# Two accumulator copies instead of four in a decoder layer with 64 experts

## The diff under test

There are two copies. Block b adds to copy b mod 2 and waits for the add of block b - 2. Copy 0 is no longer filled with zeros: SyncE stores `share` into it, four tiles at a time, as the shared network's rows come. The end reads both copies with eight DMAs into a region that holds all tiles; TensorE sums two parts for each tile, two tiles to a PSUM bank. The Newton chain for the norm runs twice, for ten tiles and for six, and VectorE writes the last two output tiles.

```diff
-        acc_d = nc.dram_tensor("acc_d", [XS * (T + P), D], F32, kind="Internal").ap()
+        acc_d = nc.dram_tensor("acc_d", [AC * (T + P), D], F32, kind="Internal").ap()    # AC = 2
...
+HALVES = ((0, 10, 10), (10, 14, 16))
+READS = ((0, 2), (2, 6), (6, 10), (10, 16))
...
-            for j in range(XS * (T + P) // P):
+            for j in range(T // P, AC * (T + P) // P):
                 sp.dma_start(acc_d[j * P:(j + 1) * P, :], pad[:, 0:D]).then_inc(pads, 16)
...
+            def set_rows(n):
+                sp.wait_ge(sd_ev, 2 * n + 2)
+                tiles4 = slice(n * GROUP, (n + 1) * GROUP)
+                sp.dma_start(set_at[:, tiles4, :], share[:, tiles4, :]).then_inc(ac_set, 16)
+
             for i in range(2, NT):
                 key_tile(i, i % 2)
+                if i == 12:
+                    set_rows(0)
+            set_rows(1)
...
+            for c, (lo, hi) in enumerate(READS):
+                for copy in range(AC):
+                    rows = slice(copy * (T + P) + lo * P, copy * (T + P) + hi * P)
+                    sp.dma_start(accl[:, copy, lo:hi, :], acc_d[rows, :].rearrange("(i p) d -> p i d", p=P)).then_inc(ac_in[c], 16)
...
+            pool.wait_ge(ac_set, 64)
+
             def add_block(n, q):
 
                 pool.wait_ge(b_y, n * XS + q + 1)
-                wait(pool, added[q], n * 16)
+                before = (q - AC) % XS
+                wait(pool, added[before], n * 16 if q < AC else n * 16 + 16)
...
+                pe.wait_ge(ac_in[c], 16 * AC)
+                for i in range(lo, hi):
+                    for copy in range(AC):
+                        last = mm(ps[:, i // 2, i % 2 * D:(i % 2 + 1) * D], ident[:], accl[:, copy, i, :],
+                                  start=(copy == 0), stop=(copy == AC - 1))
...
+            for h, (lo, mid, hi) in enumerate(HALVES):
+                n = hi - lo
+                for i in range(lo, hi + 1):
+                    if i < hi:
+                        ve.wait_ge(f_sum, i + 2 - i % 2)
+                        v.bn_stats(fst[:, i, :], ps[:, i // 2, i % 2 * D:(i % 2 + 1) * D]).then_inc(f_steps, 1)
...
+                if h:
+                    ve.wait_ge(f_out, FM)
+                st = Steps(ve, f_newton, h, 2 + 3 * NEWTON)
...
+                    for i in range(mid, hi):
+                        v.tensor_scalar(outr[:, i, :], ps[:, i // 2, i % 2 * D:(i % 2 + 1) * D], frsl[:, i - lo:i - lo + 1],
+                                        fnm[:, i:i + 1], ALU.mult, ALU.add).then_inc(f_outd, 1)
```

More of the change, by code:

```diff
@@ L54 @@
 XS = 4
+AC = 2
+HALVES = ((0, 10, 10), (10, 14, 16))
+READS = ((0, 2), (2, 6), (6, 10), (10, 16))
 GROUP = 4
@@ L219, in decoder @@
         wcol, w6 = sb("wcol", [P, 2]), sb("w6", [P, TOPK])
-        fmv, fvar, ftmp, ftmpi = sb("fmv", [P, XS, 2]), sb("fvar", [P, XS]), sb("ftmp", [P, XS]), sb("ftmpi", [P, XS], I32)
-        frsl, frs, fnm = sb("frsl", [P, XS]), sb("frs", [P, NT]), sb("fnm", [P, NT])
+        FM = HALVES[0][2]
+        fst, fmv = sb("fst", [P, NT, 6]), sb("fmv", [P, NT, 2])
+        fvar, ftmp, ftmpi, frsl = sb("fvar", [P, FM]), sb("ftmp", [P, FM]), sb("ftmpi", [P, FM], I32), sb("frsl", [P, FM])
+        fnm = sb("fnm", [P, NT])
         lastg, EB = sb("lastg", [1, 1], I32), 7
         toks = sb("toks", [P, XS], I32)
-        accl = wring[:, 0:XS * XS * D].rearrange("p (q a d) -> p q a d", q=XS, a=XS)
-        outr = prob[:, 0, 0:XS * D].rearrange("p (q d) -> p q d", q=XS)
+        accl = reg_qk[:, :].rearrange("p (a i d) -> p a i d", a=AC, i=NT)
+        outr = share
         l_xT = [sem(f"l_xT{n}") for n in range(T // N512)]
@@ L256, in decoder @@
         added = [sem(f"added{q}") for q in range(XS)]
[L257 to L261, removed]
+        ac_in, stored = [sem(f"ac_in{c}") for c in range(len(READS))], sem("stored")
+        ac_set, f_sum, f_steps, f_aggr, f_newton, f_stat, f_out, f_outd = (
+            sem(n) for n in ("ac_set", "f_sum", "f_steps", "f_aggr", "f_newton", "f_stat", "f_out", "f_outd"))
+        N_PADS = T // P + 2 + 1 + 4
         RA_N, RB_N, XN_N = 5, 3, 3
@@ L354, in _ @@
                 key_tile(i, i)
+            set_at = acc_d[0:T, :].rearrange("(i p) d -> p i d", p=P)
+            def set_rows(n):
+                sp.wait_ge(sd_ev, 2 * n + 2)
+                tiles4 = slice(n * GROUP, (n + 1) * GROUP)
+                sp.dma_start(set_at[:, tiles4, :], share[:, tiles4, :]).then_inc(ac_set, 16)
             for i in range(2, NT):
                 key_tile(i, i % 2)
+                if i == 12:
+                    set_rows(0)
+            set_rows(1)
             def weights(e, q):
@@ L366, in _ @@
                 weights(e, e)
+            set_rows(2)
             sp.wait_ge(tb_end, 1)
@@ L371, in _ @@
                 sp.sem_inc(w_ready, 1)
+            set_rows(3)
             with sp.Fori(1, NE // WS) as g:
@@ L386, in _ @@
                 sp.wait_ge(added[q], last * 16 + 16)
[L388 to L398, removed]
+            for c, (lo, hi) in enumerate(READS):
+                for copy in range(AC):
+                    rows = slice(copy * (T + P) + lo * P, copy * (T + P) + hi * P)
+                    sp.dma_start(accl[:, copy, lo:hi, :], acc_d[rows, :].rearrange("(i p) d -> p i d", p=P)).then_inc(ac_in[c], 16)
+            for pair in range(NT // 2 - 1):
+                sp.wait_ge(f_out, 2 * pair + 2)
+                sp.dma_start(out[:, 2 * pair:2 * pair + 2, :], outr[:, 2 * pair:2 * pair + 2, :]).then_inc(stored, 16)
         @block.gpsimd
@@ L624, in _ @@
             group(last, last=True)
[L627 to L646, removed]
+            for h, (lo, mid, hi) in enumerate(HALVES):
+                sc.wait_ge(f_stat, h * 2 + 2)
+                for i in range(lo, mid):
+                    a.activation(outr[:, i, :], ps[:, i // 2, i % 2 * D:(i % 2 + 1) * D], ACT.Identity,
+                                 bias=fnm[:, i:i + 1], scale=frsl[:, i - lo:i - lo + 1]).then_inc(f_out, 1)
+            sc.wait_ge(f_outd, 2)
+            sc.dma_start(out[:, NT - 2:, :], outr[:, NT - 2:, :]).then_inc(stored, 16)
+            sc.wait_ge(stored, 16 * (NT // 2))
         @block.tensor
@@ L941, in _ @@
             group(last_g, last=True)
[L944 to L950, removed]
-            pe.wait_ge(b_y, last_g * XS + XS)
[L953 to L957, removed]
+            pe.wait_ge(b_y, last_g * XS + XS)
+            for c, (lo, hi) in enumerate(READS):
+                pe.wait_ge(ac_in[c], 16 * AC)
[3 more added lines that the diff above has]
+                                  start=(copy == 0), stop=(copy == AC - 1))
+                    last.then_inc(f_sum, 1)
         @block.vector
@@ L1231, in block_step @@
                 wait(ve, added[q], n * 16)
-                v.tensor_scalar(toks[:, q:q + 1], meta[:, q, M_TOK:M_TOK + 1].bitcast(I32), float(q * (T + P)), None,
+                v.tensor_scalar(toks[:, q:q + 1], meta[:, q, M_TOK:M_TOK + 1].bitcast(I32), float(q % AC * (T + P)), None,
                                 ALU.add).then_inc(b_meta, 1)
@@ L1264, in _ @@
             group(last, last=True)
[L1267 to L1296, removed]
-                                       ALU.mult, ALU.mult).then_inc(f_stat, 1)
-                ve.wait_ge(f_stat, g * 2 + 2)
@@ L1300, in _ @@
[L1300 to L1306, removed]
+            for h, (lo, mid, hi) in enumerate(HALVES):
+                n = hi - lo
[3 more added lines that the diff above has]
+                        v.bn_stats(fst[:, i, :], ps[:, i // 2, i % 2 * D:(i % 2 + 1) * D]).then_inc(f_steps, 1)
+                    if i > lo:
+                        ve.wait_ge(f_steps, i)
+                        v.bn_aggr(fmv[:, i - 1, :], fst[:, i - 1, :]).then_inc(f_aggr, 1)
+                ve.wait_ge(f_aggr, hi)
+                if h:
+                    ve.wait_ge(f_out, FM)
+                st = Steps(ve, f_newton, h, 2 + 3 * NEWTON)
+                mean, var = fmv[:, lo:hi, 0:1], fmv[:, lo:hi, 1:2]
+                st.then(v.tensor_scalar(fvar[:, 0:n].unsqueeze(2), var, LN_EPS, None, ALU.add))
+                st.then(v.tensor_scalar(ftmpi[:, 0:n], fvar[:, 0:n].bitcast(I32), 1, None, ALU.arith_shift_right))
+                st.then(v.tensor_scalar(frsl[:, 0:n].bitcast(I32), ftmpi[:, 0:n], -1.0, float(0x5F3759DF), ALU.mult, ALU.add))
+                for k in range(NEWTON):
+                    st.then(v.tensor_tensor(ftmp[:, 0:n], frsl[:, 0:n], frsl[:, 0:n], ALU.mult))
+                    st.then(v.scalar_tensor_tensor(ftmp[:, 0:n], ftmp[:, 0:n], -0.5, fvar[:, 0:n], ALU.mult, ALU.mult))
+                    if k + 1 < NEWTON:
+                        st.then(v.scalar_tensor_tensor(frsl[:, 0:n], ftmp[:, 0:n], 1.5, frsl[:, 0:n], ALU.add, ALU.mult))
+                    else:
+                        v.scalar_tensor_tensor(frsl[:, 0:n], ftmp[:, 0:n], 1.5, frsl[:, 0:n], ALU.add, ALU.mult).then_inc(f_stat, 1)
+                ve.wait_ge(f_stat, h * 2 + 1)
```

(7 more changed lines are left out.)

## The computation

```python
x = _layernorm(x + attn(x))            # 16 heads, alibi, tanh cap, causal
x = _layernorm(x + xattn(x, ctx, ctx)) # 32 query heads, 8 key heads; this is "x2"
# mixture: softmax over 64 experts, the best 6 per token, weights made to sum to 1
g, u = split(x @ w_gate_up[e]);  act = silu(g) * u * comb[:, e]
routed = sum over e of act @ w_down[e]
shared = (silu(sg) * su) @ ws_down
out = _layernorm(x + routed + shared)
```

## Baseline

| what | us |
|---|---|
| median of three runs | 815.83 |
| the profiled execution, and its span | 815.86, 814.1 |
| TensorE busy | 704.7 (87%) |
| GpSimd busy, of it 132 indirect adds | 394.8, 205.1 |
| starts of three adds in the middle of the loop | 561.57, 564.17, 566.77 |
| one read of four copies of a tile (512 KB), from issue to landing | 4.5 |

### One profiled run, no edit

One profiled execution on the slowest core, in us unless ns is written; L12 is line 12 of the kernel. 1 busy time (PEld: TensorE's weight loads), 2 busy tenths in 40 slices (PEclk: granted clock), 3 DMA queues, 4 the chain that ended last, 5 costly groups with the idle time before them and its releaser, 6 DMA issues.

```text
span 814.1 us, 17886 instructions
## 1 busy us (share of the span) xinstructions
PE 704.7 (87%) x4644; PEld 474.6 (58%) x4645; DVE 520.1 (64%) x1692; ACT 267.9 (33%) x537; POOL 394.8 (48%) x507
## 2 busy tenths in 40 slices
PE   6954877766879999988799999999999999997484
PEld 3522544443555675765467666666666666665373
DVE  5543566665998888874656666666666666664264
ACT  1212333323556756662122222222222222221012
POOL 2300344441267777767345556655666555554300
PEclk9985666667999999999999999999999999998798
DMA  8971444400022222252268888888988899895584
GB/s 278 273 263 36 131 131 131 131 11 15 18 85 84 85 85 97 79 174 90 92 146 203 209 208 206 205 207 209 210 212 214 213 202 200 209 192 82 130 257 157
DMA packets 103773, 125.28 MB, mean 154 GB/s; under 512 B 13872, under 2 KB 83856, under 8 KB 103568
## 3 DMA queue, kind: packets, MB, share of 16 engines
q1 hardware_dynamic: 51376, 63.98, 23.8%
q0 software_dynamic: 23616, 30.69, 20.3%
q10 hardware_dynamic: 28704, 29.68, 13.9%
HBM read 71.46 MB, written 50.73 MB: 150 GB/s over the span
## 4 chain that ended last, share of the span: by engine, by line
PE 61%; SPq 14%; DVE 9%; issue 6%; POOL 4%; DMA 3%; ACT 2%; DVEq 1%; POOLq 0%; ACTq 0%
PE ps L894 18%; PE ps L913 13%; SPq L334 7%; PE ps L904 5%; SPq L323 5%; PE ps L770 4%; PE ps L884 3%; PE ps L779 3%; PE ps L759 3%; PE ps L739 2%; PE ps L949 2%; PE ps L748 2%; DMA reg_q<-reg_qk 2%; POOL rows_d L465 1%; PE ps L690 1%
## 5 line engine op out<-in xcount | busy, mean ns | idle before, releaser
L480 POOL DMA_INDIRECT acc_d<-reg_q,toks x132 | 205.1, 1554 | 161.5 <-DVE reg_q L1242 142.3
L894 PE MATMUL ps<-wring,reg_q 128*128 x528 | 179.5, 463 | 1.2 <-DVE reg_q L1212 1.2
L913 PE MATMUL ps<-wring,reg_q 88*128 x528 | 136.6, 380 | 0.6 <-ACT reg_q L607 0.6
L913 PEld LDWEIGHTS ps<-wring,reg_q 88*128 88x128 f32 x528 | 100.0, 191 | 36.9 <-issue 3.9
L465 POOL DMA_INDIRECT rows_d<-x_sb,slot x96 | 93.4, 973 | 37.9 <-issue 26.1
L894 PEld LDWEIGHTS ps<-wring,reg_q 128*128 128x128 f32 x528 | 90.6, 192 | 29.8 <-issue 2.1
L607 ACT ACTIVATE reg_q<-ps 88x256 f32<-88x256 f32 x132 | 50.0, 379 | 134.0 <-PE ps L904 110.6
L611 ACT ACTIVATE reg_q<-ps 128x176 f32<-128x176 f32 x132 | 41.9, 317 | 138.7 <-PE ps L894 138.7
L1212 DVE COPY reg_q<-ps 128x256 f32<-128x256 f32 x132 | 56.1, 425 | 47.6 <-PE ps L884 44.7
L1242 DVE TENSOR_SCALAR reg_q<-ps,wcol 128x256 f32<-128x256 f32 x132 | 63.8, 484 | 33.2 <-PE ps L913 32.7
L1222 DVE TENSOR_TENSOR reg_q<-reg_q,ps 128x176 f32<-128x176 f32 x132 | 44.6, 338 | 48.4 <-ACT reg_q L611 48.2
(11 more groups left out here) (197 smaller groups left out, 1115.5 us busy)
## 6 DMA issues: line engine op xcount, KB each, us to landing
wring<-in_wgu SPq DMA_DIRECT2D x64, 352.0 KB
reg_q<-rows_d ACTq DMA_DIRECT2D x134, 136.0 KB, 3.1
wring<-in_wdn SPq DMA_DIRECT2D x64, 176.0 KB
acc_d<-pad SPq DMA_DIRECT2D x68, 128.0 KB, 1.9
rows_d<-pad ACTq DMA_DIRECT2D x4, 2176.0 KB, 8.5
wring<-acc_d SPq DMA_DIRECT2D x16, 512.0 KB, 4.5
acc_d<-reg_q,toks POOLq DMA_INDIRECT x132, 4.6
xT_sb<-in_xT SPq DMA_DIRECT2D x4, 512.0 KB, 7.4
```

Source lines behind the costliest of these rows:

```text
L480: g.indirect_dma_start(out=acc_d[:, :], out_offset=bass.IndirectOffsetOnAxis(ap=toks[:, q:q + 1], axis=0), in_=y_sb[:, q, :], in_offset=No ...
L894: last = mm(ps[:, 2 + r, 0:2 * F], xgT[:, r, c * P:(c + 1) * P], wring[:, bass.ds(w_slot * W_SLOT + c * 2 * F, 2 * F)], start=(c == 0), st ...
L913: last = mm(ps[:, 6 + r, 0:D], actT[0:FH, r, c * P:(c + 1) * P], wring[0:FH, bass.ds(slots[0] * W_SLOT + WGU + c * D, D)], start=(c == 0), ...
```

## Expected

Three places, each with its own limit: late query tiles at the start, reads and Newton chains at the end, the adds' wait in the loop. 815.8 - 16.5 - 18 + 4 = 785.3, predicted 785 us, range 772 to 804.

## Measured

Faster: a run takes 0.79% less time than it did.

The changed kernel takes 809.3 us (median of 20 runs, 804.69 to 818.61) against 815.86 us before (20 runs). The ratio is 0.9921 with a 95% interval of 0.9899 to 0.9943: faster by 0.8%, where 3.8% was forecast and 772 to 804 us was the range.

What follows compares the result with a forecast made beforehand.

Steps and rivals of the forecast that it cites:

- The start: Before the first query tile: dropping fifty zero stores removes TensorE's idle time almost whole, about 16.5 us saved.
- The end: From the last add's landing to the span's end: about 30 us instead of 48.6, 18 us saved.
- The loop: Expert blocks' indirect adds: waiting two blocks back needs 5.35 us against TensorE's 5.2 per two blocks; 4 us charged.
- the four result buffers absorb some of it: In the expert loop: result buffers take up part of the longer wait for adds, so only 4 us was charged.
- the restart: In the expert loop: time from a release to GpSimd's start of the next add, about 0.75 us.
- the landing: In the expert loop: an add lands 4.6 us after its start in the median, 6.5 at most.
- The strongest way to the other side: Adds set the loop's pace, landing after 5.3 us on average: 56 us more, ending at 838 us; slower given 0.06.
- within 1%: Outcome class for the whole kernel: time within 1% of the kernel before, chance 0.05.

## Afterwards

### Why the prediction failed

**The main cause of the measured outcome.** The change gains about 32 us outside the loop and gives about 26 us back inside it, because each indirect add now waits for the add two blocks earlier instead of four. That wait alone, put into the kernel before, cost 26.5 us (816.16 to 842.66). With waits and copies for four blocks put back into the changed kernel (two copies left out of the final sum), it took 784.21 us, 32.0 us below the kernel before and 25 us below the 809.3 us of the change; from the first add to the last it took 348.3 us, where the change took 374.9. The two effects add up: 816.2 - 32.0 + 26.5 = 810.7 us. Of the 32.0 us, the start has 15.6 (the stores put back alone) and the end 16.8, which was read from one trace of each kernel and not undone by itself.

**The start was right.** 16.5 us were forecast for dropping fifty zero stores ahead of the query tiles, a little more than the whole idle time of 16.23 us that it was to remove. With the fifty stores put back the changed kernel took 15.6 us more. TensorE's idle time ahead of the first scores went from 16.23 us to 1.30 us; VectorE's 4.43 us on the bias of x, formerly hidden in it, now delays the first softmax.

**The end was right within two microseconds, with errors that cancel.** The forecast was 30 us from the last landing to the end, instead of 48.6, and it measured 31.8. The reads of both copies took 16.1 us where 18.3 were put down; sums and statistics of the last six tiles took 6.5 us instead of 4.7, and the second Newton chain, which was to follow them at once, waited 1.6 us for ScalarE's tenth tile.

**The loop is the step that failed.** The prediction named the mechanism: one landing of 4.6 us and a restart of about 0.75 us make 5.35 us for two blocks, against 5.2 us at TensorE's pace. That excess of 0.15 us makes about 10 us over 66 rounds, and it charged 4 us, because "the four result buffers absorb some of it". The wait cost 26.5 us. Two things were wrong:

- The round of two blocks was put down too short, and it was the restart, not the landing. A pair of adds measured 5.72 us (374.9 us for 65.5 pairs), 0.37 us above the 5.35, which makes 24 us over the loop. Read one by one from the trace, the adds landed 4.69 us after their start on average, and the add two blocks later started 1.03 us after that landing on average. The 0.75 us put down for this restart is its least: of 130 adds 92 began within 0.80 us of the landing that they waited for; 29 began later, because GpSimd had only just issued the add before (1.85 us after that one's start), and 9 for other reasons. An add here has two conditions, the landing of the add two blocks before and GpSimd's turn after the add just before, and the later one counts.
- Buffers absorb a delay once; they can't absorb a pace. An add runs at 2.86 us per block, and 131 intervals at that pace are 375 us. Before, the loop took 349.2 us with all its stalls, 2.67 us per block, and with b - 4 the adds had 10.4 us (four blocks) to land. The four result buffers only mean that VectorE and TensorE stall some blocks later: VectorE's token step, which reuses a buffer of four blocks earlier, waited 35.1 us for adds, where before it waited for none.

The cost does not grow evenly with a shorter distance: three blocks are 7.8 us, and the slowest landing with four copies and a restart are 6.6 + 0.75 = 7.35 us. With four copies and a wait for block b - 3 the kernel took 783.77 us, no more than with b - 4. The number of copies in memory played no part: the wait cost its 26.5 us on four copies, and the landing took 4.7 us on average with two copies and 4.8 with four.

The strongest way to the other side, by which the adds set the loop's pace, is what happened, at about half the size that it was given: 26 us and not 56, with a landing of 4.7 us on average and not 5.3. It deserved its place in the sum, not a chance of 0.06; the outcome, faster by 0.8%, fell into the class "within 1%", which had been given 0.05.

The Trainium skill, page "DMA: Bandwidth & Descriptors", section "Anatomy of one DMA — SWDGE (gpsimd) path", gives a DMA issued by GpSimd 2.0 us and its bytes over 436 GB/s, an estimate of 2.3 us for one block of 128 KB; by that the wait for b - 2 would have been free. The traces disagree: the adds landed 3.6 us after their start at the least and 4.8 us in the median, with the DMA engines 80% busy. The same section of the Trainium skill says that an earlier DMA's completion is told only once its last byte is confirmed in memory, which agrees with the restart seen here beginning after the landing and not after GpSimd's 1.55 us.

### What to carry to other kernels

When a buffer or a copy is taken away, put down the circle that is left: latency of the slowest step under load, plus the restart, against the number of blocks that the copies allow times the period. Where the first is the longer, as 5.35 against 5.2 us here, the circle sets the pace, and its whole excess is to be multiplied by the number of rounds; the buffers ahead of it did not help here. When the two are that close, the mean of the whole round counts, restart and all: the 0.37 us that were missing here made 24 us. The saving in stores and reads was real and independent of the wait, so three copies would be the next thing to try; that needs one more copy zeroed and read at the end, and was not tried.

### What was not expected of the hardware

- Under a wait for the second last, GpSimd's indirect adds mostly lock into pairs 1.85 us apart (1.55 us of work and 0.30 us) that repeat every 5.72 us on average. Spaced evenly at 2.60 us, as they are with four copies, the adds had the same median landing (4.8 us), so the pairing moves no data faster.
- The granted clock fell to its lower level, 1.2 GHz, for about 10 us in the cross attention of the profiled run of after (0.53 from 230 to 241 us) and not in the same work before, although TensorE had been as busy in the 30 us ahead of it (24.4 us in both), and 4 us of lead were gone. The change doesn't decide it: the clock fell at nearly the same time with the fifty stores put back (0.50 from 232 to 241 us), and it stayed at 1.00 from 205 to 260 us in the kernel with four copies and a wait for b - 4, whose start is that of the change. What decides it stays open.
